# Four PSUM banks for the experts' hidden chunks, one for side work, a longer lag, and full-row products

## The edit

1. Hidden chunks rotate over four banks (0, 1, 2, 6) instead of three. All side work of the jobs and the scan uses bank 5 alone; only attention's own fills and the first job's router logits are in bank 6. The placing of the scan's output avoids more slots.
2. The second product follows six slots after the first (four before); there are seven `hid` buffers (five before) and six pairs of high and low parts (four before).
3. The scan's input is transposed and projected two slots later, and the scan starts two slots later.
4. The low part of the gates and the scan's offsets, products of 64 and 34 rows before, are filled with zeros to 128 rows. The factor for the gates' low part is `b2hl` in all its rows, against zeros.
5. In the first job 13 chunks are split instead of 12, with other engines for some of their parts. Its preparation, and one split of weights during attention, stand at other slots.
6. The last job's result is evacuated, turned, added and stored in two halves. The first batch's normalised input is written half by ScalarE and half by VectorE. One throw-away product at the start is half as wide.

```diff
-GATE_LAG, HI_LAG, LO_LAG, LAG = 1, 2, 3, 4
+GATE_LAG, HI_LAG, LO_LAG, LAG = 1, 2, 3, 6
-NPB = 4
-NHP = 3
+NPB = 6
+NHP = 4
...
-    "turn_q": 1, "add_q": 5, "turn_k": 1, "add_k": 9, "split": 18, "split_low": 30, "score": (35, 35, 40, 43),
+    "turn_q": 1, "add_q": 5, "turn_k": 1, "add_k": 9, "split": 18, "split_low": 38, "score": (35, 35, 40, 43),
...
-IDLE_FIRST = 4
+IDLE_FIRST = 3
...
-    SCAN.append(max(end(0, 2 * _i + 1) + 15, SCAN[-1] + SCAN_SLOTS if SCAN else 0))
+    SCAN.append(max(end(0, 2 * _i + 1) + 17, SCAN[-1] + SCAN_SLOTS if SCAN else 0))
...
-LO_POOL = [(1, 5, 7, 10, 12, 15, 17) for _ in JOBS]
-LO_DVE = [() if busy else (0, 2, 3, 9, 14) for busy in BUSY]
+LO_POOL_BY = {
+    "first": (2, 7, 10, 12, 13, 17), "early": (1, 5, 7, 10, 12, 15, 17), "busy": (1, 5, 7, 10, 12, 15, 17),
+    "late": (1, 5, 7, 10, 12, 15, 17), "last": (1, 5, 7, 10, 12, 15, 17),
+}
+LO_DVE_BY = {
+    "first": (0, 1, 4, 5, 9, 15, 16), "early": (0, 2, 3, 9, 14), "busy": (), "late": (0, 2, 3, 9, 14),
+    "last": (0, 2, 3, 9, 14),
+}
+HI_DVE_BY = {"first": (13,), "early": (), "busy": (), "late": (), "last": ()}
+HI_POOL_BY = {"first": (15,), "early": (), "busy": (), "late": (), "last": ()}
...
-SCAN_IN = {"stats": 8, "aggregate": 9, "normalise": 11, "transpose": 12, "bu": 14}
-SCAN_OUT = {"direct": 0, "product": 1, "add": 2}
+SCAN_IN = {"stats": 8, "aggregate": 9, "normalise": 11, "transpose": 14, "bu": 16}
+SCAN_OUT = {"direct": 0, "product": 0, "add": 1}
...
-        ("prepare1", "gateT"), ("prepare2", "gateT"), ("scan_in", "transpose")),
-    6: (("attend", "transpose"), ("attend", "values"),
-        ("prepare1", "logits"), ("prepare2", "logits"), ("scan_out", "direct"), ("scan_in", "bu")),
+        ("prepare1", "logits"), ("prepare2", "logits"), ("prepare1", "gateT"), ("prepare2", "gateT"),
+        ("scan_out", "direct"), ("scan_in", "transpose"), ("scan_in", "bu")),
+    6: (("attend", "transpose"), ("attend", "values"), ("prepare1", "logits")),
...
-S0, S1 = 5, 6
+HIDDEN = (0, 1, 2, XV)
...
-        cd = sb("cd", [CD_LOW + 2, D])
-        cdhl = sb("cdhl", [CD_LOW + 2, G, D], F32R)
+        cd = sb("cd", [P, D])
+        cdhl = sb("cdhl", [P, G, D], F32R)
...
-        gate_lo = sb("gate_lo", [NE, 512], F32R)
+        gate_lo = sb("gate_lo", [2 * NE, 512], F32R)
...
-                    nc.tensor.matmul(y[:], b2hl[0:NE], gate_lo[:], start=False, stop=False)
+                    nc.tensor.matmul(y[:], b2hl[:], gate_lo[:], start=False, stop=False)
...
+                        if q == LAST:
+                            for cols in (LEFT, RIGHT):
+                                nc.scalar.activation(yT[:, cols], y_ps[q % 2][:, cols], ACT.Identity, bias=sb2sum[:]).then_inc(yT_ready, 1)
```

More of the change, by code:

```diff
@@ L118 @@
 BUSY = [any(steps_at(s) for s in range(NH * q, NH * (q + 1))) for q in range(len(JOBS))]
-LO_POOL = [(1, 5, 7, 10, 12, 15, 17) for _ in JOBS]
-LO_DVE = [() if busy else (0, 2, 3, 9, 14) for busy in BUSY]
+KIND = ["busy" if BUSY[q] else ("first" if q == 0 else "last" if q == len(JOBS) - 1 else "early" if q < 3 else "late")
+        for q in range(len(JOBS))]
+LO_POOL_BY = {
+    "first": (2, 7, 10, 12, 13, 17), "early": (1, 5, 7, 10, 12, 15, 17), "busy": (1, 5, 7, 10, 12, 15, 17),
+    "late": (1, 5, 7, 10, 12, 15, 17), "last": (1, 5, 7, 10, 12, 15, 17),
+}
@@ L126 @@
 PREPARE = {
     "stats": -21, "aggregate": -20, "normalise": -20, "transpose": -14, "turned": -14, "high": -12,
-    "logits": -12, "low": -11, "maxima": -11, "replace": -10, "below_max": -10, "tanh": -9,
-    "reciprocal": -8, "choose": -7, "scale": -5, "gateT": -3, "gate_copy": -3, "gate_parts": 3,
+    "logits": -12, "low": -11, "maxima": -11, "replace": -10, "below_max": -10, "tanh": -9, "reciprocal": -8,
+    "choose": -7, "scale": -5, "gateT": -3, "gate_copy": -3, "gate_parts": 3,
 }
 FIRST_PREPARE = {
-    "stats": -56, "aggregate": -55, "normalise": -67, "transpose": -39, "turned": -38, "logits": -35,
@@ L134 @@
-    "high": -46, "low": -17, "maxima": -38, "replace": -36, "below_max": -34, "tanh": -35, "reciprocal": -26,
-    "choose": -25, "scale": -22, "gateT": -17, "gate_copy": -24,
+    "stats": -59, "aggregate": -55, "normalise": -67, "transpose": -39, "turned": -38, "logits": -34,
+    "high": -46, "low": -13, "maxima": -38, "replace": -36, "below_max": -34, "tanh": -34, "reciprocal": -26,
+    "choose": -23, "scale": -18, "gateT": -16, "gate_copy": -20,
 }
 FINISH = {"evacuate": 5, "transpose": 7, "add": 7}
-SCAN_IN = {"stats": 8, "aggregate": 9, "normalise": 11, "transpose": 12, "bu": 14}
@@ L158 @@
 for _c in range(NC):
-    for _task, _first, _last in (("prepare1", "logits", "maxima"), ("prepare2", "logits", "maxima"), ("scan_in", "bu", "bu")):
+    for _task in ("prepare1", "prepare2"):
+        for _first, _last in (("transpose", "turned"), ("logits", "maxima"), ("gateT", "gate_copy")):
+            TAKEN.update(range(slot(_task, _first, _c), slot(_task, _last, _c) + 1))
+    for _task, _first, _last in (("finish1", "transpose", "add"), ("finish2", "transpose", "add"),
+                                 ("scan_in", "transpose", "transpose"), ("scan_in", "bu", "bu")):
         TAKEN.update(range(slot(_task, _first, _c), slot(_task, _last, _c) + 1))
@@ L193, with logits_bank @@
 PROJECTED, SCORES, WEIGHTS = (0, 1), (3, 4), (2, 5)
-FILLS = {bank: sorted((slot(task, what, c), n, c) for n, (task, what) in enumerate(SIDE[bank]) for c in range(NC))
+SB, XV = 5, 6
+def logits_bank(task, c):
+    return XV if task == "prepare1" and job(0, c) == 0 else SB
+FILLS = {bank: sorted((slot(task, what, c), n, c) for n, (task, what) in enumerate(SIDE[bank]) for c in range(NC)
+                      if what != "logits" or logits_bank(task, c) == bank)
          for bank in SIDE}
-S0, S1 = 5, 6
+HIDDEN = (0, 1, 2, XV)
 def fills(bank, task, what, c):
@@ L223, in program @@
         ps = [ctx.enter_context(nc.psum_tensor(f"bank{i}", [P, 512], F32)) for i in range(8)]
-        hid_ps, y_ps, bu = ps[0:3], ps[3:5], ps[7]
+        hid_ps, y_ps, bu = [ps[bank] for bank in HIDDEN], ps[3:5], ps[7]
         idn = sb("idn", [P, P])
@@ L464, in spread_gates @@
                 half, c = JOBS[q]
-                sp.wait_ge(emptied[S0], fills(S0, f"prepare{half + 1}", "gateT", c) + 1)
+                sp.wait_ge(emptied[SB], fills(SB, f"prepare{half + 1}", "gateT", c) + 1)
                 sp.dma_start(gates[q % 2], gateT[q % 2][0:NE]).then_inc(gates_out[q % 2], 16)
@@ L484, in store @@
             def store(c):
-                sp.wait_ge(emptied[S0], fills(S0, "finish2", "transpose", c) + 1)
                 dst = out_by_chunk[c // 2, c % 2:c % 2 + 1].rearrange("o p k d -> (o p) k d")
+                if job(1, c) == LAST:
+                    for half in range(2):
+                        if half == 0:
+                            sp.wait_ge(emptied[SB], fills(SB, "finish2", "transpose", c) + 1)
+                        else:
+                            sp.wait_ge(right_added, 1)
+                        batches = slice(half * G // 2, (half + 1) * G // 2)
+                        sp.dma_start(dst[:, batches], block_of(c)[:, batches]).then_inc(stored, 16)
+                    return
+                sp.wait_ge(emptied[SB], fills(SB, "finish2", "transpose", c) + 1)
                 sp.dma_start(dst, block_of(c)).then_inc(stored, 16)
@@ L557, in stages @@
                             pool.wait_ge(hid_done, (q - 1) * NH)
-                        pool.wait_ge(emptied[S0], fills(S0, task, "transpose", c) + 1)
+                        pool.wait_ge(emptied[SB], fills(SB, task, "transpose", c) + 1)
                         nc.gpsimd.tensor_scalar(xh[q % 2][:], xT[:], 1.0, 0.0, ALU.mult, ALU.add).then_inc(xh_ready, 1)
@@ L595, in attend @@
                     if b > 0:
-                        act.wait_ge(filled[S1], fills(S1, "attend", "transpose", b - 1) + 1)
+                        act.wait_ge(filled[XV], fills(XV, "attend", "transpose", b - 1) + 1)
                     act.wait_ge(ln_step[2], 4 * b + 4)
-                    for k in range(TI):
+                    for k in range(TI if b else TI // 2):
                         last = nc.scalar.activation(xna[:, k], res[:, k, b], ACT.Identity, bias=nmean[:, b % 2, k:k + 1],
@@ L602, in attend @@
                 for b in due(s, "attend", "x_turned"):
-                    act.wait_ge(filled[S1], fills(S1, "attend", "transpose", b) + 1)
+                    act.wait_ge(filled[XV], fills(XV, "attend", "transpose", b) + 1)
                     if b > 0:
-                        act.wait_ge(filled[S1], fills(S1, "attend", "values", b - 1) + 1)
-                    nc.scalar.copy(xTa[:], ps[S1][:]).then_inc(emptied[S1], 1)
+                        act.wait_ge(filled[XV], fills(XV, "attend", "values", b - 1) + 1)
+                    nc.scalar.copy(xTa[:], ps[XV][:]).then_inc(emptied[XV], 1)
                 for i, what in enumerate("qk"):
@@ L670, in stages @@
                     for c in due(s, task, "turned"):
```

(72 more changed lines are left out.)

120 lines of the change are left out of this document (73 added, 47 removed).

## The computation

```python
x = x + attention(layernorm(x))     # 8 batches, 512 tokens, width 128, XPOS, decay after softmax
x = x + ffn(layernorm(x))           # "half 1"
x = x + scan(layernorm(x))
x = x + ffn(layernorm(x))           # "half 2", same weights

def ffn(x):                         # top 8 of 64 experts of width 32, and 2 shared ones of width 256
    probs = softmax(xf @ router_w + router_b); tw, ti = top_k(probs, 8); tw = tw / sum(tw)
    routed = sum_e gate[:, e] * (silu(xf @ w1[e] + b1[e]) @ w2[e] + b2[e])
    return routed + sum_s (silu(xf @ sw1[s] + sb1[s]) @ sw2[s] + sb2[s])

def scan(x):                        # state of 32, 512 steps, one after the other
    Bu = x @ B_w.T + B_b; Du = x @ D_w.T + D_b
    state = tanh(state * exp(A) + bu_t)
    return states @ C_w.T + C_b + Du
```

## Where the time went without the edit

| | before |
|---|---|
| time, median of 3 runs (lowest to highest) | 697.46 us (695.67 to 697.55) |
| profiled execution: its time / span | 695.32 us / 693.5 us |
| granted TensorE clock, mean | 0.997 |
| TensorE busy | 667.6 us (96%) |
| VectorE / ScalarE / GpSimd busy | 503.4 / 446.6 / 322.1 us |
| chain that ended last: TensorE / VectorE / issue / ScalarE / GpSimd | 79 / 13 / 3 / 3 / 2% |

### One profiled run, no edit

One profiled execution on the slowest core, in us unless ns is written; L12 is line 12 of the kernel. 1 busy time (PEld: TensorE's weight loads), 2 busy tenths in 40 slices (PEclk: granted clock), 3 DMA queues, 4 the chain that ended last, 5 costly groups with the idle time before them and its releaser, 6 DMA issues.

```text
span 693.5 us, 10307 instructions
## 1 busy us (share of the span) xinstructions
PE 667.6 (96%) x2913; PEld 456.6 (66%) x2913; DVE 503.4 (73%) x1676; ACT 446.6 (64%) x1186; POOL 322.1 (46%) x307
## 2 busy tenths in 40 slices
PE   8999989899999899999989999999999999999997
PEld 4677767676666656666656576666766667777664
DVE  3777797659577887859696958687686866676563
ACT  5666635566557667766767666777667774666663
POOL 3767651554544435353626343544335352635242
PEclk9999999999999999999999999999999999999999
DMA  6743205648483829091837457483919391939390
GB/s 203 181 100 104 47 17 121 138 96 163 95 164 86 173 52 206 25 215 22 185 75 168 91 127 147 90 169 79 195 28 214 73 212 29 209 89 214 88 213 16
DMA packets 54112, 85.24 MB, mean 123 GB/s; under 512 B 6692, under 2 KB 15528, under 8 KB 53928
## 3 DMA queue, kind: packets, MB, share of 16 engines
q1 hardware_dynamic: 54056, 84.60, 56.5%
HBM read 76.18 MB, written 4.19 MB: 116 GB/s over the span
## 4 chain that ended last, share of the span: by engine, by line
PE 79%; DVE 13%; issue 3%; ACT 3%; POOL 2%; POOLq 0%; DVEq 0%
PE bank L1005 18%; PE bank L1021 9%; PE bank L1023 9%; PE bank L1022 9%; PE bank L919 6%; PE bank L1002 4%; PE bank L996 4%; PE bank L946 4%; PE bank L997 3%; PE bank L937 3%; DVE hid L783 3%; PE bank L970 2%; DVE u L807 2%; PE bank L1048 1%; PE bank L981 1%
## 5 line engine op out<-in xcount | busy, mean ns | idle before, releaser
L577 POOL TENSOR_TENSOR hid_lo<-hid,hid_hi 128x512 fp32r<-128x512 f32 x112 | 144.0, 1286 | 294.3 <-ACT hid_hi L653 294.3
L643 ACT ACTIVATE bank<-bank,b 128x512 f32<-128x512 f32 x256 | 167.0, 652 | 74.2 <-PE bank L1023 72.1
L783 DVE TENSOR_TENSOR hid<-bank,spread 128x512 f32<-128x512 f32 x256 | 174.4, 682 | 46.3 <-PE bank L1002 27.9
L1005 PE MATMUL bank<-hid,w 128*128 128x512 f32 x366 | 186.7, 592 | 0.0
L1021 PE MATMUL bank<-xh,w1l 128*128 128x512 f32 x320 | 178.3, 557 | 0.8 <-DVE hid L783 0.8
L807 DVE SCALAR_TENSOR_TENSOR u<-st,aexp,bank 128x2 f32<-128x2 f32 x512 | 108.1, 211 | 76.8 <-ACT st L659 74.2
L659 ACT ACTIVATE st<-u 128x2 f32<-128x2 f32 x512 | 103.7, 203 | 92.6 <-DVE u L807 92.4
L1022 PE MATMUL bank<-xl,w1h 128*128 128x512 f32 x320 | 126.5, 395 | 0.0
L1023 PE MATMUL bank<-xh,w1h 128*128 128x512 f32 x320 | 126.2, 394 | 0.0
L1021 PEld LDWEIGHTS bank<-xh,w1l 128*128 128x128 f32 x320 | 60.5, 189 | 37.8 <-issue 21.5
L653 ACT CAST hid_hi<-hid 128x512 fp32r<-128x512 f32 x137 | 83.4, 609 | 1.0 <-DVE hid L783 0.9
(11 more groups left out here) (104 smaller groups left out, 868.3 us busy)
## 6 DMA issues: line engine op xcount, KB each, us to landing
spread<-gates SPq DMA_DIRECT2D x256, 256.0 KB, 9.3
turned<-raw SPq DMA_DIRECT2D x32, 128.0 KB, 2.3
w<-W SPq DMA_DIRECT2D x10, 256.0 KB, 3.0
res<-X SPq DMA_DIRECT2D x8, 256.0 KB, 4.2
gates<-gateT SPq DMA_DIRECT2D x16, 128.0 KB, 2.2
gateT<-gates SPq DMA_DIRECT2D x16, 128.0 KB, 6.2
out<-res SPq DMA_DIRECT2D x8, 256.0 KB, 9.8
rope<-ropes SPq DMA_DIRECT2D x1, 1024.0 KB, 7.4
```

Source lines behind the costliest of these rows:

```text
L577: nc.gpsimd.tensor_tensor(hid_lo[:, n % NPB], hid[:, n % NSB], hid_hi[:, n % NPB].bitcast(F32), ALU.subtract).then_inc(lo_pool, 1)
L643: nc.scalar.activation(act_out, hid_ps[n % NHP][:], ACT.Silu, bias=b1[:, j:j + 1]).then_inc(silu_ready, 1)
L783: nc.vector.tensor_tensor(hid[:, n % NSB], hid_ps[n % NHP][:], spread[:, r // GC % NGB, r % GC], ALU.mult).then_inc(gated_ready, 1)
L1005: nc.tensor.matmul(y[:], w2[:, cols], hid[:, n % NSB], start=(j == 0), stop=(j == NH - 1)).then_inc(used, 1)
```

## Expected

TensorE was taken to bound the kernel from slot 0 to the end, busy 96% of the span. The terms 8.5 + 9 + 4 + 1.5 - 4 = 19 us led from 697.5 to 678.5 us, range 671 to 688.

## Measured

The kernel now needs 1.6% less time.

| | before | changed |
|---|---|---|
| time, median | 697.28 us (4 runs) | 685.57 us (4 runs, 684.28 to 686.63) |
| ratio | | 0.9836, 95% interval 0.9812 to 0.986 |
| span of the profiled execution | 693.5 us | 683.3 us |
| slot 0 (first product of the first job) starts at | 115.24 us | 117.89 us |
| slot 0 to the end | 578.3 us | 565.4 us |

The kernel is 11.7 us faster. The predicted time was 678.5 us with a range of 671 to 688. The two rows on slot 0 are the useful split, read from one profiled execution of each kernel: the jobs from slot 0 on gained 12.9 us, and attention ahead of them lost 2.7.

A forecast was written before the change was run, and what follows sets the result against it.

The forecast's parts named there:

- the padding of the short-row products: Gates' low parts and scan offsets: a short product costs 0.4 us extra; 6.4 us in 16 jobs plus about 3, together 9.
- the fourth bank: Hidden chunks: with the longer lag it covers waits for low parts (4.5 us) and a free hidden bank (0.8); 4 us taken.
- two slots more for the scan's input: Transpose of the scan's normalised input: two slots of about 1.7 us cover each of seven waits, 9.5 us; 8.5 taken off.
- The waits for low parts: TensorE's 4.5 us of waits for low parts, covered by the longer lag and fourth bank, within a 4 us term.
- The new waits of the single side bank: One bank for all side work must be emptied before each refill by TensorE; 4 us of new waits allowed.
- The rival that it would cost 51 us: Single side bank: TensorE waits 1.6 us twice per job, about 725 us; chance of slower by over 0.3% was 0.04.
- The 1.5 us from the start and the tail: Halving the last job's tail and the first batch's normalisation: a gain of about 1.5 us.

## Review

### Why the prediction was right in direction and 7 us too far

The forecast was 19 us faster, 678.5 us; the kernel became 11.7 us faster, 685.6 us, within the range given.

**The main cause of the gain is the padding of the short-row products.** With it alone the kernel before took 687.3 us instead of 697.2. Only the fourth bank is of the same size, and that was measured only with the scan later (below). The forecast gave the padding 9 us: 6.4 for the 16 low parts of the gates and about 3 for the 8 offsets of the scan's output. The traces show that all 24 cost about 0.4 us each, some 9.5 us of TensorE's own time. From the first job's start to the end 6.9 us arrived. The rest of the 9.9 us isn't the padding's: 2.0 us lie ahead of the first job, and a kernel without padding, with the scan alone later, started its first job just as early (113.2 us instead of 115.2). The term was sized as if TensorE bound every job. It doesn't: where the scan's steps run, a job ends in a wait for VectorE, and the time saved earlier in it is waited away (the fourth job lasted 36.9 us with and without the padding, the last but one 30.8 instead of 31.2).
In the kernel before, the full-row product right behind a 64-row one is slowed as well. The Trainium skill's page "TensorEngine Tiling (Array Packing)", section "Key Properties", states that changing the tiling mode drains TensorE. If a product of 64 rows counts as such a change, which no trace names, the price is paid twice, on the way in and on the way out, and the trace agrees: 0.43 us for the 64-row product and 0.43 for the next, 0.23 once both are full. The page "TensorE: Matmul & The Clock Gate" of the Trainium skill says, in "Why this matters for your kernels", that a single product of 32 rows takes as long as one of 128. In this stream of full-row products the 64-row one took 0.2 us longer, and the measurement decides.

**The step that failed most is that two slots more for the scan's input remove its waits, 8.5 us.** They removed the waits by name and not the lateness behind them. VectorE gates the chunks, does the router's arithmetic, the LayerNorms and the scan steps in one fixed order, and TensorE meets its lateness at the next product that needs any of it. With the later scan alone the kernel took 701.0 us instead of 697.2: 9.5 us of waits for the normalised input had gone, 14 stops for gated chunks stood there, and behind one stop of 1.9 us for an unemptied side bank the granted clock was 0.75 of full speed. From the first job to the end it lost 6.2 us; about 3.5 of them are an estimate for two such stretches of lower clock, and where the other 2.7 went the list of waits doesn't show. In the changed kernel, with the scan put back to its old slots, the waits for its input returned with 11.2 us and the time from the first job to the end grew by only 1.7 us.

**The fourth bank was sized far too small.** The forecast took it by the 0.8 us that TensorE waited for a gated chunk before. That wait depends on the rest of the schedule: with padding and three banks it was 1.2 us with the scan at its old slots and 7.3 with the scan later. In the changed kernel those waits are 12.4 us in 20 stops with three banks and 3.7 us in 5 with four, and the fourth bank alone is worth 6.5 us from the first job on (7.4 against a trace without the changed kernel's stretch of lower clock there). With four banks and the longer lag the later scan no longer costs anything, as told above; which of the two makes it harmless was not taken apart.

**The waits for low parts (4.5 us) did go**, as forecast, but 3.1 of them were one wait in the first job, and in its place the first job waits 1.8 us for a normalised input from GpSimd. The lag of six, the single side bank, the first job's new slots and the halved tail were not taken apart. Together they are the step from the kernel with padding and later scan (579.6 us from the first job on) to the changed kernel with three hidden banks (571.9), 7.7 us. Of these, 4.2 us lie in the first job, from its first product to that of the second (33.6 and 29.4 us); and the two stretches of lower clock that the first of these kernels has behind the start of the first job are gone in the second, about 3.5 us by the estimate above.

**The new waits of the single side bank**, allowed 4 us, measured 5.2 by name: 1.9 us for the copy of the turned input, 1.7 for the bank after the scan's input, 1.4 for an addition and 0.2 for the gates, in seven stops of 0.2 to 1.4 us. Another 2.6 us, in five stops for the copy of the scan's turned input, can't be put down to the bank alone, as with the same single bank and the scan at its old slots there were none. What the single bank costs in time was not measured by itself. The rival that it would cost 51 us is refuted.

**The 1.5 us from the start and the tail.** The first transposes of attention started 0.5 us earlier (7.99 instead of 8.49 us), and from the last second product to the end 4.2 us passed instead of 4.9. But in the whole the last job's end gained nothing: from the start of the last chunk's first product to the end it took 10.7 us, 10.6 before, as with the longer lag more second products stand behind the last chunk. And the first job began 2.7 us later, not earlier. The forecast left out what the moved weight split could do: the masking of the first job's logits on VectorE stood 5.57 us behind GpSimd's row of instructions (3.72 us before, 0.42 us undisturbed), TensorE idled 4.8 us and then ran some 5 us at the lower clock level. With that split at its old slot the changed kernel took 680.1 us instead of 685.6. That this lies close to the forecast is luck: the forecast's terms for the scan and the fourth bank were wrong in opposite ways. How much of the 5.5 us belongs to the slot and how much to the chance of the two engines' meeting stays open: the same instruction also took 0.88 us in a kernel with the moved split.
The Trainium skill's page "SBUF — State Buffer", section "Who interferes with whom", has this rule: a VectorE instruction with two inputs in SBUF contends with a GpSimd instruction that reads SBUF, the shared ports are an exclusive lock, and the order of issue decides who blocks. The traces agree that one of the two stands: with the split put back VectorE's masking took 0.41 us and GpSimd's instruction 1.58 instead of 1.27. But in the changed kernel VectorE waited for more than one GpSimd instruction, a whole unbroken row of them.

So the time from the first job to the end fell by 12.9 us in four steps, each read from one execution: the padding took off 6.9 us, the later scan added 8.2, lag, side bank, first job and tail together took off 7.7, and the fourth bank 6.5. About 3.5 us of the second step are an estimate for two stretches of lower clock; they come back in the third, and one such stretch makes the fourth look smaller than it is. Attention gave 2.7 us back.

### What to carry to other kernels

A wait names the product that was late, not what must change: where an engine runs its work in one fixed order and is late, moving the reader gives the wait another name. Give the fast engine more to go on with (a buffer, a bank) and then look at the time of the stretch, not at that wait, nor at the sum of the listed ones: with the scan alone later that sum fell from 15.6 to 13.8 us, and the stretch became 6.2 us longer.

Pad a short-row product inside a stream of full-row ones and look at the product behind it too; the price is read from the spacing of starts, since the records' own lengths misled here (627 ns for a product that became cheaper). What it saves arrives only in jobs that TensorE paces: 6.9 of 9.5 us here.

When work of GpSimd is moved, look which VectorE instructions with two SBUF inputs it now meets: here one of 0.42 us grew to 5.57, and TensorE stopped 4.8 us behind it.

### What the runs showed of the hardware

- A masking operation of 128x256 elements on VectorE, 0.42 us by itself, took from 0.41 to 5.57 us where it met a row of GpSimd instructions of 0.6 to 1.3 us each. It got its turn at once, after one of them, or only at the row's end, and no trace shows what decided.
- A stop of TensorE can have a second price: after 1.9 us of waiting the granted clock of the 4 us stretches around and behind it was 0.75 and 0.82, after 4.8 us it was 0.50, the lower of the two levels, for 4 us. The same 3.1 us wait in the first job was followed by 0.68 in one kernel and by full clock in another, so the second price is not paid each time. In time it was 0.9 us in the first job of the changed kernel, which lasts 30.3 us with a stretch of 0.57 and 29.4 without.
- A product of 34 rows cost what one of 64 did: about 0.4 us over a full-row product in either case, in a stream of full-row products.
